# A graph layer on one core: segment scans without carries, query rows in bf16 parts, a gather ring of twenty steps

### What does this kernel compute?

```python
xn = _layernorm(x)
q, k, v = xn @ Wq + bq, xn @ Wk + bk, xn @ Wv + bv      # 4 heads of 64
alpha = sum(q[dst] * k[src], axis=-1) / sqrt(64)        # one score per edge and head
m     = segment_max(alpha, dst)
ex    = exp(alpha - m[dst])
out   = segment_sum(ex / segment_sum(ex, dst)[dst] * v[src], dst)
```

### What does the change do?

In the edge stage the forward and backward scans over a chunk (each 68 rows x 128 edges) run once, from a neutral start. Two new products on TensorE give, for every edge, the sum of marks up to it from either side; the carry enters later as max(scan, sum + carry). One copy takes four rows of ends instead of three and then one. Both carries come back together. Softmax steps, sums and weighting move one or two steps earlier within a chunk.

The query rows are kept as three bf16 parts whose sum is the fp32 number. The node stage splits them (two copies on ScalarE, two subtractions on GpSimd per tile) and stores them to DRAM; before the edge stage they are read into `slots`, whose rows grow from 260 to 384 words. The transposed one-hot is bf16, and three bf16 products per half replace one of fp32. The gathered rows have a ring of 20 steps (24 before), the loops over chunks take five chunks per turn (three before), and the row numbers of the steps are loaded by half chunks. Stores of the node stage are split at row 112.

```diff
-RING = 3
+RING = 5
+KVR = 20
+WR = 4
+QP = 3
+PITCH = QP * D // 2
+QL = 5
...
@@ node_phase: stores, query parts
-                sp.dma_start(qm_d[ds(n * P, P), :], qm[:, b, :]).then_inc(s_qmo[b], 16)
+                for lo, hi in PARTS:
+                    sp.dma_start(qm_d[ds(n * P + lo, hi - lo), :], qm[lo:hi, b, :]).then_inc(s_qmo[b], 16)
...
+                    pool.tensor_tensor(qr[:, t.half, :], qf[:, t.half, :], qp[:, t.pos, 0, :], ALU.subtract).then_inc(s_rest, 1)
+                    pool.tensor_tensor(qp[:, t.pos, 2, :], qr[:, t.half, :], qp[:, t.pos, 1, :], ALU.subtract).then_inc(s_lo, 1)
...
+                    act.activation(qp[:, t.pos, 0, :], qf[:, t.half, :], ACT.Copy).then_inc(s_hi, 1)
+                    act.activation(qp[:, t.pos, 1, :], qr[:, t.half, :], ACT.Copy).then_inc(s_mid, 1)
+                        act.dma_start(q_d[ds(t.n * P + lo, hi - lo), :], qp[lo:hi, t.pos, :, :].rearrange("p a d -> p (a d)")
...
@@ chunk_bodies
-    turns = (NCH - 2 * RING) // RING
-    with eng.Fori(1, turns + 1) as i:
+    turns = NCH // RING - 1
+    with eng.Fori(1, turns) as i:
...
@@ step_tables
+            act.wait_ge(s_in, 16 * (4 * (GC + 1) + 1))
+            for g in range(QL):
+                for lo, hi in PARTS:
+                    act.dma_start(c.slots[lo:hi, 1 + g * (NT // QL):1 + (g + 1) * (NT // QL), :].bitcast(BF16),
+                                  q_rows[g, lo:hi, :, :]).then_inc(st.q_in[min(g, 1)], 16)
...
@@ edge_phase
-        kv = sb("kv", [EP, RING, SPC, 2, ROW])
+        kv = sb("kv", [EP, KVR, 2, ROW])
-        rb = sb("rb", [128, RING, SPC, EG], BF16)
+        rb = sb("rb", [128, 2, SPC // 2, EG], BF16)
-        ohT = sb("ohT", [P, OR, 2, EP])
+        ohT = sb("ohT", [P, OR, 2, EP], BF16)
-        wv = sb("wv", [EP, RING, 2, SLOT])
+        wv = sb("wv", [EP, WR, 2, SLOT])
...
-                    wait(pool, S["weighted"], (k.c - RING) * SPC + s + 1)
+                    wait(pool, S["weighted"], k.c * SPC + s - KVR + 1)
...
+                    dve.wait_ge(S["fwd_own"], k.c + 1)
+                    dve.tensor_tensor_scan(bwd[:, ::-1], marksT[:, 1, ::-1], fwd[:, ::-1], NEG, ALU.add, ALU.max
+                                           ).then_inc(S["bwd_own"], 1)
                 if s == 3:
-                    dve.tensor_copy(row[:, RF0:RB0 + 1, 1:R + 1], rows3).then_inc(S["fwd_rows"], 1)
+                    dve.tensor_copy(row[:, RF0:RB1 + 1, 1:R + 1], rows4).then_inc(S["fwd_rows"], 1)
+                    dve.tensor_tensor_scan(row[:, RBO, 1:R + 1][:, ::-1], row[:, RB0, 1:R + 1][:, ::-1],
+                                           row[:, RB1, 1:R + 1][:, ::-1], NEG, ALU.add, ALU.max).then_inc(S["bwd_rows"], 1)
                 if s == 4:
-                    dve.tensor_copy(carry_in[:, 0:1], cinT[0]).then_inc(S["segmax"], 1)
-                    dve.tensor_tensor_scan(fwd[:, :], marksT[:, 0, :], scoreT, carry_in[:, 0:1], ALU.add, ALU.max
-                                           ).then_inc(S["segmax"], 1)
-                    dve.tensor_tensor_scan(bwd[:, ::-1], marksT[:, 1, ::-1], fwd[:, ::-1], NEG, ALU.add, ALU.max
-                                           ).then_inc(S["bwd_own"], 1)
-                if s == 5:
-                    dve.tensor_copy(row[:, RB1, 1:R + 1], rowb).then_inc(S["bwd_rows"], 1)
-                if s == 6:
-                    dve.tensor_copy(carry_in[:, 1:2], cinT[1]).then_inc(S["segmax"], 1)
-                    dve.tensor_tensor_scan(bwd[:, ::-1], marksT[:, 1, ::-1], fwd[:, ::-1], carry_in[:, 1:2],
-                                           ALU.add, ALU.max).then_inc(S["segmax"], 1)
+                    dve.wait_ge(S["sums"], k.c + 1)
+                    dve.wait_ge(S["carries"], k.c + 1)
+                    dve.tensor_copy(carry_in[:, :], cinT).then_inc(S["segmax"], 1)
+                    for f in range(2):
+                        dve.wait_ge(S["segmax"], 3 * k.c + 1 + f)
+                        dve.scalar_tensor_tensor(bwd[:, :], sums[f], carry_in[:, f:f + 1], bwd[:, :], ALU.add, ALU.max
+                                                 ).then_inc(S["segmax"], 1)
...
-                    add = prv.step(s - 3)
+                    add = prv.step(s - 2)
-                    if prv.step(s - 1):
-                        onehot(*prv.step(s - 1))
+                    if prv.step(s):
+                        onehot(*prv.step(s))
...
-                    if prv.step(s - 1):
-                        weight(*prv.step(s - 1))
+                    if prv.step(s):
+                        weight(*prv.step(s))
...
+                if isinstance(q, int) and q in (0, NT // QL):
+                    pe.wait_ge(st.q_in[0 if q == 0 else 1], 32 if q == 0 else 32 * (QL - 1))
                 for j in range(2):
-                    m = pe.matmul(pq[s % 2][0:EP, j * D:(j + 1) * D], ohT[:, s % OR, j, :],
-                                  c.slots[:, ds(n + 1, 1), 0:D].rearrange("p a d -> p (a d)"), start=True, stop=True)
+                    for part in range(QP):
+                        m = pe.matmul(pq[s % 2][0:EP, j * D:(j + 1) * D], ohT[:, s % OR, j, :],
+                                      c.slots[:, ds(n + 1, 1), part * D // 2:(part + 1) * D // 2]
+                                      .rearrange("p a d -> p (a d)").bitcast(BF16), start=part == 0, stop=part == QP - 1)
...
+                    for f in range(2):
+                        m = pe.matmul(sums[f], marks[:, f, :, :].rearrange("p h t -> p (h t)"), upto[:, f, :],
+                                      start=True, stop=True)
+                    m.then_inc(S["sums"], 1)
...
```

More of the change, by code:

```diff
@@ L45 @@
 SPARE = NE
+PARTS = ((0, 112), (112, P))
 TU = 6
@@ L138, in __init__, with add_slots, there @@
         self.lane = sb("lane", [128, 1])
-        self.slots = sb("slots", [P, NT + 1, SLOT])
         self.mixmat = sb("mixmat", [128, KC, D])
+    def add_slots(self, ctx, nc):
+        self.slots = ctx.enter_context(nc.sbuf_tensor("slots", [P, NT + 1, PITCH], F32))
+class Lagged:
+    def __init__(self, g, j, lag):
+        m = 2 * g.off + j - lag
+        self.n, self.turn = 2 * GU * g.k + m, g.k + m // (2 * GU)
+        self.pos, self.half = m % (2 * GU), m % GU
+    def there(self):
+        return not isinstance(self.n, int) or 0 <= self.n < NT
 class Group:
@@ L200, in node_phase @@
         s1 = sb("s1", [P, 2, D])
+        qf = sb("qf", [P, GU, D])
+        qr = sb("qr", [P, GU, D])
+        qp = sb("qp", [P, 2 * GU, QP, D], BF16)
         eq = sb("eq", [P, 2, D])
@@ L236, in node_phase @@
         s_qk = sem("qk_taken")
+        s_qf, s_hi, s_rest, s_mid, s_lo = (sem(n) for n in ("q_made", "q_high", "q_rest", "q_middle", "q_low"))
+        s_qo = [sem(f"q_out{b}") for b in range(2 * GU)]
         s_vs = sem("vs_taken")
@@ L292, in body @@
                     sp.wait_ge(s_vs, n + 1)
-                    sp.dma_start(kv_d[ds(n * P, P), :], kv[:, j, :]).then_inc(s_kvo[j], 16)
-                    sp.dma_start(s1_d[ds(n * P, P), :], s1[:, j, :]).then_inc(s_s1o[j], 16)
+                    for lo, hi in PARTS:
+                        sp.dma_start(kv_d[ds(n * P + lo, hi - lo), :], kv[lo:hi, j, :]).then_inc(s_kvo[j], 16)
+                    for lo, hi in PARTS:
+                        sp.dma_start(s1_d[ds(n * P + lo, hi - lo), :], s1[lo:hi, j, :]).then_inc(s_s1o[j], 16)
                     if j or g.within(1, NGR):
@@ L301, in _ @@
                 for b in range(2):
-                    sp.wait_ge(s[b], 16 * (NT // 2))
+                    sp.wait_ge(s[b], 32 * (NT // 2))
+            for b in range(2 * GU):
+                sp.wait_ge(s_qo[b], 32 * ((NT + 2 * GU - 1 - b) // (2 * GU)))
         @block.vector
@@ L339, in tile @@
                 dve.wait_ge(s_g[0], n + 1)
-                dve.tensor_tensor(c.slots[:, ds(n + 1, 1), 0:D].rearrange("p a d -> p (a d)"),
-                                  pqk[0:P, 0:D], bias[:, 0, :], ALU.add)
-                wait(dve, s_kvo[j], 16 * g.i)
+                wait(dve, s_rest, n - GU + 1)
+                dve.tensor_tensor(qf[:, Lagged(g, j, 0).half, :], pqk[0:P, 0:D], bias[:, 0, :], ALU.add).then_inc(s_qf, 1)
+                wait(dve, s_kvo[j], 32 * g.i)
                 dve.tensor_tensor(kv[:, j, 0:D], pqk[0:P, D:2 * D], bias[:, 1, :], ALU.add).then_inc(s_qk, 1)
@@ L442, in with_bias, with q_rest, q_low @@
                 pool.tensor_tensor(xnb[:, j, :], xn[:, g.b, j, :], bias[:, 3, :], ALU.add).then_inc(s_xnb, 1)
+            def q_rest(g, j):
+                t = Lagged(g, j, 2)
+                if t.there():
+                    pool.wait_ge(s_hi, t.n + 1)
+                    wait(pool, s_lo, t.n - GU + 1)
+                    pool.tensor_tensor(qr[:, t.half, :], qf[:, t.half, :], qp[:, t.pos, 0, :], ALU.subtract).then_inc(s_rest, 1)
+            def q_low(g, j):
+                t = Lagged(g, j, 4)
+                if t.there():
+                    pool.wait_ge(s_mid, t.n + 1)
```

(152 more changed lines are left out.)

50 lines of the change are left out of this document (15 added, 35 removed).

### Where does the old version spend its time?

One profiled execution on the slowest core, in us unless ns is written; L12 is line 12 of the kernel. 1 busy time (PEld: TensorE's weight loads), 2 busy tenths in 40 slices (PEclk: granted clock), 3 DMA queues, 4 the chain that ended last, 5 costly groups with the idle time before them and its releaser, 6 DMA issues. The chain is left out here.

```text
span 2664.4 us, 50606 instructions
## 1 busy us (share of the span) xinstructions
PE 2142.3 (80%) x8980; PEld 1466.5 (55%) x8981; DVE 2032.5 (76%) x6136; ACT 1312.1 (49%) x4776; POOL 1431.5 (54%) x1564
## 2 busy tenths in 40 slices
PE   8999956788878888888788888758999997488880
PEld 3444533555555555555555555447888886366660
DVE  5766435999999999999999999827888887344446
ACT  1222300777767777777777777823444443122220
POOL 2333005776667666666666667215777777244440
PEclk9999977999999999999999999979999998699995
DMA  3333105777777777777777777252221222233339
GB/s 123 120 118 118 44 26 177 231 221 202 206 207 199 206 203 202 203 201 199 205 204 202 201 198 216 65 160 70 62 76 59 78 65 60 71 97 93 97 85 294
DMA packets 204146, 390.40 MB, mean 147 GB/s; under 512 B 49421, under 2 KB 121373, under 8 KB 203985
## 3 DMA queue, kind: packets, MB, share of 16 engines
q0 software_dynamic: 97024, 259.51, 35.3%
q1 hardware_dynamic: 97882, 121.40, 14.0%
q10 hardware_dynamic: 9079, 7.96, 0.9%
HBM read 326.99 MB, written 61.11 MB: 146 GB/s over the span
## 5 line engine op out<-in xcount | busy, mean ns | idle before, releaser
L898 POOL DMA_INDIRECT e_kv<-kv_rows,e_idx x880 | 869.5, 988 | 399.8 <-issue 244.2
L1062 ACT ACTIVATE e_wv<-e_kv,e_ex 128x65 f32<-128x65 f32 x3520 | 872.3, 337 | 139.1 <-PE e_pa L1126 135.9
L1116 PE MATMUL e_pq<-slots,e_ohT 125*128 x1760 | 510.7, 415 | 81.4 <-DVE e_ohT L931 59.3
L1126 PE MATMUL e_pa<-e_wv,e_oh 128*125 128x260 f32 x1760 | 502.7, 409 | 14.1 <-ACT e_wv L1062 5.4
L1116 PEld LDWEIGHTS e_pq<-slots,e_ohT 125*128 125x128 f32 x1760 | 318.1, 198 | 245.9 <-issue 211.8
L939 DVE TENSOR_TENSOR e_prod<-e_pq,e_kv 128x512 f32<-128x512 f32 x440 | 294.8, 670 | 76.4 <-issue 57.6
L1126 PEld LDWEIGHTS e_pa<-e_wv,e_oh 128*125 128x125 f32 x1760 | 302.8, 192 | 83.3 <-issue 21.0
L945 DVE TENSOR_REDUCE e_score<-e_prod 128x8 f32<-128x512 f32 x440 | 297.1, 675 | 4.4 <-issue 1.4
L1825 POOL DMA_INDIRECT expert_rows<-m_y,m_dest x108 | 127.8, 1183 | 192.8 <-DVE m_y L1907 185.9
L960 DVE SCALAR_TENSOR_TENSOR slots<-slots,e_keep,e_pa 125x260 f32 x440 | 208.7, 474 | 13.4 <-PE e_pa L1126 7.2
L1679 PE MATMUL d_pffn<-d_W,d_fT 128*125 128x256 f32 x800 | 188.4, 384 | 0.0
(11 more groups left out here) (286 smaller groups left out, 3260.7 us busy)
## 6 DMA issues: line engine op xcount, KB each, us to landing
e_rb<-step_rows SPq DMA_DIRECT2D x55, 512.0 KB, 5.6
e_kv<-kv_rows,e_idx POOLq DMA_INDIRECT x880, 3.8
m_tk<-token_rows SPq DMA_DIRECT2D x108, 126.0 KB
kv_rows<-n_kv SPq DMA_DIRECT2D x50, 252.0 KB
f_ya<-expert_rows SPq DMA_DIRECT2D x25, 448.0 KB
n_xt<-in_x_dram SPq DMA_DIRECT2D x25, 250.0 KB
skip_rows<-n_s SPq DMA_DIRECT2D x50, 125.0 KB
mixq_rows<-n_qm SPq DMA_DIRECT2D x50, 125.0 KB
```

The source lines that it names most:

```text
L898: pool.indirect_dma_start(out=kv[:, k.ring, s, j, :], out_offset=None, in_=kv_d[:, :], in_offset=bass.IndirectOffsetOnAxis(ap=idx[:, k.rin ...
L1062: m = act.activation(w4[:, j, h, :], kv[:, k.ring, s, j, D + h * VH:D + (h + 1) * VH], ACT.Copy, scale=ex[:, k.ring, h, 2 * s + j:2 * s + ...
L1116: m = pe.matmul(pq[s % 2][0:EP, j * D:(j + 1) * D], ohT[:, s % OR, j, :], c.slots[:, ds(n + 1, 1), 0:D].rearrange("p a d -> p (a d)"), sta ...
L1126: m = pe.matmul(pa[s % 2][0:P, 0:SLOT], oh[:, s % OR, j, :], wv[:, k.place(s), j, :], start=j == 0, stop=j == 1)
```

### How long did it take before?

| | before |
|---|---|
| time, median of 3 runs (2659.74 to 2663.95) | 2660.19 us |
| profiled execution, its time and span | 2666.08 us, span 2664.4 us |
| busy: TensorE, VectorE, ScalarE, GpSimd | 2142.3, 2032.5, 1312.1, 1431.5 us |
| mean granted TensorE clock, share of full | 0.94 |
| first gather of the edge stage, last ones | 418 us, about 1684 us |
| gathers: number, mean | 880, 988 ns |
| a gather from issue to landing, median | 3.8 us |

### What was predicted before the run?

The prediction took VectorE's work per chunk of the edge stage, with the waits it cannot fill, to set the pace. Its terms summed as 2660 - 97 + 8, about 2570 us, with 2520 to 2625 as range.

### Faster or slower?

Run time went down by 2.5%.

The kernel after the change takes 2596.64 us (median of 4 runs, 2595.16 to 2600.5) where the kernel before takes 2662.07 us (4 runs, 2659.74 to 2667.97): the ratio is 0.9753, 95% interval 0.9733 to 0.9773, some 65 us less. The profiled execution has a span of 2594.4 us against 2664.4.

The account below looks back on a forecast made before the run.

Parts of the forecast that it names:

- The uncarried scans: Edge stage, VectorE: two carried scans and two copies go, two plain 68x128 operations come; 0.75 us a chunk, 41 us in all.
- The bf16 one-hot: Edge stage, VectorE: writing the transposed one-hot in bf16 saves an estimated 70 ns in each of 440 steps, 31 us.
- Turns of the loop: Edge stage, VectorE: sixteen turns of the loop over chunks become nine, at 3.6 us each, saving 25 us.
- The reload of the queries: Before the edge stage: reading 9.6 MB of query parts back into slots may cost about 8 us, partly hidden.
- What was counted as nothing: TensorE's query products, two fp32 to six bf16, in the edge stage and the splitting in the node stage: no time counted.
- The feared slower end: Edge stage: gathers five steps ahead instead of eight show one 3.8 us landing per chunk; adds 209 us, near 2780; slower 0.10.

### Why was the prediction right in kind and too large in size?

2570 us was predicted, within 2520 to 2625, and 2596.64 us was measured. The side and the mechanism were right; of a forecast gain of 90 us, 65 came. A chunk of the edge stage was put at 23.5 us, though the 1270 us over 55 chunks it started from make 23.1; measured from chunk to chunk the mean was 23.24 us, and no term used it.

**Main cause.** VectorE's own time in the edge stage set the time, before and after, and the change shortened it in three places of similar size. The time from one chunk to the next, where no turn of the loop falls between (a plain chunk), went from 22.33 to 21.45 us, about half of it by the scans and half by the one-hot, and the turns of the loop over chunks, which hold VectorE some 4 us each, from 15 to 8. Over the 54 intervals between 55 chunks that is 47.5 us and 20.5 us. With the one-hot alone put back to fp32 the kernel took 2624.44 instead of 2596.64 us; with the scans alone changed in the kernel before, 2626.84 instead of 2665.33 us; with fewer turns alone, 2633.25 instead of 2665.33 us.

**The uncarried scans: right mechanism, size nearly twice too large.** This is the step that failed. I put 0.75 us a chunk, 41 us, on them; with that part alone in the kernel before, a plain chunk fell by 0.42 us, 23 us in all. Read from the start of each VectorE instruction to the start of the next, the scans, the operations that replace them and their copies gave 0.59 us; the two replacing operations had been priced by a 287 ns row of the same shape and took 347 ns each. A term that I had put at nothing took 0.34 us back: the earlier steps bring the factor that rescales a node's slot directly in front of its use, and VectorE idles 0.22 us of that in each chunk. The eight one-hots of a chunk, still fp32 but with other neighbours, gave 0.17 us that nobody forecast. I named savings for links between scans, but at the forecast's price the operations alone give 0.74 us (two scans and two copies, 480 + 476 + 209 + 147, less 2 x 287 ns). With the scans alone the kernel gained 38 us, close to my 41, but that is luck: some 12 us of it came from shorter turns of the loop (2.89 us extra each instead of 3.69), for a cause that was not tried, and the full change did not keep them (4.35 us).

**The bf16 one-hot: right.** Forecast 31 us from an estimate of 70 ns per step; the fp32 form put back cost 28 us, and 0.50 us per plain chunk is 63 ns per step. My rows gave only the bounds, 0 and 200 ns, so that the 70 came so close was not read from them. The Trainium skill says why it can be so (VectorE: DVE Perf Modes, "The perf-mode tier table (the rule you actually need)"): `tensor_copy` and `tensor_scalar` run at twice the base rate on fp32 in SBUF and at four times on bf16. From the 0.96 GHz that the Trainium skill gives for VectorE on the same page one would estimate 256/2 - 256/4 = 64 cycles, 67 ns; the trace agrees, with medians of 343 ns where fp32 is written from bf16 and 277 ns where both are bf16.

**Turns of the loop: right, a little large.** I read 3.6 us per wait and counted seven turns fewer, 25 us. Seven fewer came, but each costs 4.35 us extra after the change instead of 3.69, so 20.5 us are left. That the wait belongs to the turn and not to the work in it is shown by the kernel before with six chunks per turn: half the waits, about the same length each, 32 us less. ScalarE shows that a turn as such need not cost that: with three chunks per turn, in the kernel before, its waits at a turn were at most 0.2 us; with five, in the kernel after, and with six they were 2.6 to 3.1 us. The Trainium skill (Runtime: NRT & Kernel Launch, "Instruction fetch mechanics") says that a taken branch to code outside the window that is loaded has to fetch it before the engine goes on. VectorE's count of waits, one per turn with three, five and six chunks, agrees, and so does ScalarE's wait that came only with a longer body; that it is this fetch which lasts some 4 us is only argued here.

**The reload of the queries: right, but without a working.** Forecast 8 us, a number worked out from no row; the first score product came 8.9 us later. GpSimd waited 10.8 us instead of 2.65 for a small load of indices, while the reload held 80% of the DMA engines' time; in the three kernels with the reload this wait was 8.8 to 10.8 us, in the three without it 2.6 to 3.5. The forecast had the reload itself in mind, not a small load behind it.

**What was counted as nothing: right.** TensorE's query products, six in bf16 for two in fp32: with two of the six kept the time was 2597.04 us, unchanged. The kernel before with the scans alone and the kernel after with the one-hot in fp32 differ in the query parts, the ring of gathered rows and the chunks per turn, and their plain chunks take 21.91 and 21.95 us, so none of these sets a plain chunk. The splitting in the node stage hides behind TensorE, busy for 200 of 200 us.

**The feared slower end did not come.** With gathers five steps ahead of the scores instead of eight, one landing of 3.8 us per chunk would have cost 209 us. VectorE waited 20.6 us for gathers in the whole edge stage, all of it before 500 us (16.0 us there in the kernel before), and in 1000 us of the steady part GpSimd still waited 157 us for ring space.

The terms close: -47.5 (plain chunks) -20.5 (turns) +8.9 (start) -7.9 (stages behind, no cause given) -3 (the ends of the edge stage) is -70 us, the difference of the two profiled spans.

### What carries over to other kernels?

Where one engine is full, price a change by that engine's own start-to-start time between the same instruction of successive turns: it separates work, loop turns and start, which the busy share mixes. Price an operation likewise, from its start to the start of the next, not by its duration: in the kernel before a scan of 398 ns that the next instruction need not wait for held VectorE for 327 ns, one of 476 ns that the next does wait for held it for 511 ns, and in the kernel after a copy of four elements, 312 ns long in the mean, held it for 78 ns. Price a new operation by a row of the same kind, not only of the same shape, and when steps are moved earlier, look for a value that is now made directly in front of its use. A turn of a hardware loop can cost a full engine microseconds, so before rewriting the work, count the turns: doubling the body alone gave half of this change's gain.

### What was not expected of the hardware?

With two query products per step instead of six, TensorE's granted clock averaged 0.77 of full speed from 800 to 1200 us (0.94 with six), and the kernel took the same 2597 us: with four products fewer to do, the lower clock of an engine off the path cost nothing. And a loop turn was not the same thing for two engines: with three chunks per turn VectorE waited some 3.7 us at each in the kernel before, ScalarE 0.2 us. The gains of the parts do not add: with scans and turns changed but the one-hot in fp32 the kernel gained 41 us over the kernel before, where the scans alone gave 38 and fewer turns alone 32, because the length of a turn itself differs from kernel to kernel (2.89 to 4.60 us extra). What sets it stays open.
